# Attention scores with the keys on the partitions, in place of transposed probabilities

### Which function is being tuned?

```python
x = x + 0.5 * ffn(layernorm(x), w_gate, w_up, w_down)      # x: 2 x 2048 x 256, f32
x = x + attention(layernorm(x), Wq, Wk, Wv, Wo)
x = x + 0.5 * ffn(layernorm(x), w_gate, w_up, w_down)      # HIDDEN = 768, silu(gate) * up

def attention(h, Wq, Wk, Wv, Wo):                          # 16 heads, 4 key/value heads, D = 64
    q, k, v = rope(split(h @ Wq)), rope(split(h @ Wk)), split(h @ Wv)
    scores = einsum('bkgqd,bkpd->bkgqp', q, k) * D ** -0.5
    scores = where(causal, scores, -1e30)
    probs = softmax(scores, axis=-1)
    return einsum('bkgqp,bkpd->bkgqd', probs, v) @ Wo
```

### Which lines change?

Scores are computed twice. A first pass, with the queries on the partitions and the rounded keys alone, gives VectorE the row maxima of a tile. VectorE then writes, for each head, the identity matrix scaled by the negative maxima (`diag`). The second pass has the keys on the partitions and the 128 queries of all four heads in the 512 columns: a matmul of ones with `diag` puts the negative maximum of its query into each column, two matmuls add the scores, and on the diagonal one more adds the mask. ScalarE's exponential of that bank is already laid out as the value matmul wants it. GpSimd adds the probabilities of a tile's blocks into one tile of 128 x 512 (`row_acc`), and a matmul with ones sums that over the partitions; VectorE takes the reciprocal. Scores, projections, turns and outputs share one ring of six banks, and the value sums have two banks. Value matmuls follow their scores by one group of four blocks. The rows of `wout` are loaded in the order of heads that the value matmuls now produce.

```diff
-S_BANKS = 5
+RING = 6
 EPS = 1e-5
 DEQUANT = 1.0 / 127.0
 MASKED = -1e30
-P_SLOTS = 9
+P_SLOTS = 17
 STAGE_SLOTS = 4
-ROW_SLOTS = 8
...
+DIAG_SLOTS = 4
+GROUP = 4
+AHEAD = 6
+S_AHEAD = 3
+EARLY = 3
+LEAD = 24
...
+            for t in range(AHEAD, tiles):
+                a = self.start[t] - t - 4
+                tile(t, max(a - 12, 0), max(a - 7.5, 2.5), max(a - 3.5, 5))
+            for u in range(S_AHEAD, tiles):
+                a = self.start[u] - u - 4
+                scores(u, max(a, 0), max(a + u, 2.5))
+            for u in range(tiles):
+                g = (self.start[u + 1] - 1) // GROUP
+                timed.append((GROUP * (g + 2) + 3.9, ("SUM", u)) if u < tiles - 1 else (end + 3.9, ("SUM", u)))
+                if u < tiles - 1:
+                    timed.append((GROUP * (g + 3) + 1.5, ("Y", u)))
+            if which == "body":
+                for t in range(AHEAD):
+                    proj = end - 32 + 4 * t if t < STAGE_SLOTS else end - 10 + 2 * (t - STAGE_SLOTS)
+                    turn = end - 11.5 + t if t < STAGE_SLOTS else end - 2 + t - STAGE_SLOTS
+                    tile(t, proj, proj + 4.5, turn)
+                for u in range(S_AHEAD):
+                    scores(u, end - 7 + 2.6 * u, end - 4.6 + 2.6 * u)
+            timed.sort(key=lambda x: x[0])
+            self.steps = []
+            groups = end // GROUP
+            for g in range(groups + 1):
+                top = GROUP * (g + 1) if g < groups else 1e9
+                mine = [s for at, s in timed if GROUP * g <= at < top and s[0] != "SUM"]
+                sums = [s for at, s in timed if GROUP * g <= at < top and s[0] == "SUM"]
+                n = min(GROUP, end - GROUP * g)
+                for i in range(n):
+                    self.steps.append(("ST", GROUP * g + i))
+                    if GROUP * g + i >= 2:
+                        self.steps.append(("ACC", GROUP * g + i - 2))
+                    self.steps += mine[len(mine) * i // n:len(mine) * (i + 1) // n]
+                if n <= 0:
+                    self.steps += [("ACC", i) for i in range(end - 2, end)]
+                    self.steps += mine
+                if g >= 1:
+                    for i in range(GROUP * (g - 1), min(GROUP * g, end)):
+                        u, j = self.blocks[i]
+                        if j == 0 and u >= 2 and ("SUM", u - 2) not in self.steps:
+                            self.steps.append(("SUM", u - 2))
+                        self.steps.append(("PV", i))
+                        if which == "body" and i == self.start[tiles - 1] + AHEAD - 1:
+                            self.steps.append(("MOVE",))
+                self.steps += [s for s in sums if s not in self.steps]
...
+        self.ring = [s for s in self.steps if s[0] in ("PROJ", "S", "Q", "K", "ST", "Y")]
+        self.ring_no = {s: i for i, s in enumerate(self.ring)}
+        self.emptied, count = {}, {"act": 0, "dve": 0, "exp": 0}
+        for s in self.ring:
+            engine = "exp" if s[0] == "ST" else "act" if s[0] in ("PROJ", "Q", "K") else "dve"
             count[engine] += 1
-            self.t_emptied[s] = count[engine]
+            self.emptied[s] = (engine, count[engine])
         self.n_emptied = count
...
+        diag = sb("diag", [P, DIAG_SLOTS, G, P], F32R)
...
-        score_bank = bank[0:S_BANKS]
-        turn_bank = bank[5:7]
-        attn_bank = bank[7]
-        gate_bank, up_bank, ffn_bank = bank[0:2], bank[2:4], [bank[4], bank[7]]
+        ring_bank = bank[0:RING]
+        turn_bank = attn_bank = bank[6:8]
...
@@ GpSimd @@
+                    elif s[0] == "ACC":
+
+                        i = s[1]
+                        u, j = plan.blocks[i]
+                        if j == 0:
+                            continue
+                        pool.wait_ge(exp_done, count("block", i + 1))
+                        if j == 1:
+                            pool.wait_ge(sum_ready, count("unit", u - 1))
+                        else:
+                            pool.wait_ge(added, count("acc", plan.acc_no[i]))
+                        other = probsT[:, (i - 1) % P_SLOTS, :] if j == 1 else row_acc[:, u % 2, :]
+                        nc.gpsimd.tensor_tensor(row_acc[:, u % 2, :], probsT[:, i % P_SLOTS, :], other, ALU.add).then_inc(added, 1)
...
@@ ScalarE @@
+                    elif s[0] == "ST":
+
+                        i = s[1]
+                        act.wait_ge(ring_ready, count("ring", plan.ring_no[s] + 1))
+                        act.wait_ge(pv_done, count("block", i - P_SLOTS + 1))
+                        act.wait_ge(added, count("acc", plan.adds_until(i - P_SLOTS)) if i != P_SLOTS else count("acc", 0))
+                        if i == P_SLOTS:
+                            act.wait_ge(sum_ready, count("unit", 1))
+                        nc.scalar.activation(probsT[:, i % P_SLOTS, :], ring_bank[plan.bank(s)][:, :], ACT.Exp).then_inc(exp_done, 1)
...
@@ VectorE @@
                     elif s[0] == "S":
+                        _, u, h, c = s
+                        src = ring_bank[plan.bank(s)][:, 0:plan.width(u, c)]
+                        dve.wait_ge(ring_ready, count("ring", plan.ring_no[s] + 1))
+                        if plan.chunks(u) == 1:
+                            nc.vector.tensor_reduce(neg_max[:, u % DIAG_SLOTS, h:h + 1], src, AX_X, ALU.max,
+                                                    negate=True).then_inc(ring_emptied["dve"], 1)
                         else:
+                            nc.vector.tensor_reduce(chunk_max[:, u % 2, h, c:c + 1], src, AX_X, ALU.max).then_inc(ring_emptied["dve"], 1)
+                    elif s[0] == "D":
+
+                        u = s[1]
+                        slot, n = u % DIAG_SLOTS, plan.chunks(u)
+                        dve.wait_ge(ring_emptied["dve"], count("dve", plan.emptied["S", u, G - 1, n - 1][1]))
+                        if n > 1:
+                            nc.vector.tensor_reduce(neg_max[:, slot, :], chunk_max[:, u % 2, :, 0:n], AX_X, ALU.max,
+                                                    negate=True).then_inc(neg_done, 1)
+                            dve.wait_ge(neg_done, count("multi", plan.multi_no[u] + 1))
+                        old = plan.start[(u - DIAG_SLOTS) % TILES + 1] - 1
+                        dve.wait_ge(ring_ready, count("ring", plan.ring_no["ST", old] + 1 if plan.blocks and u != S_AHEAD else 0))
+                        nc.vector.tensor_tensor(diag[:, slot, :, :], ident[:, :].unsqueeze(1).broadcast_to([P, G, P]),
+                                                neg_max[:, slot, :].unsqueeze(2).broadcast_to([P, G, P]), ALU.mult).then_inc(diag_ready, 1)
                     elif s[0] == "SUM":
+                        u = s[1]
+                        dve.wait_ge(sum_ready, count("unit", u + 1))
+                        dve.wait_ge(attn_ready, count("unit", u))
+                        nc.vector.reciprocal(recipT[:, :], attn_bank[u % 2][:, PAIRS * P:2 * PAIRS * P]).then_inc(recip_done, 1)
+                        dve.wait_ge(recip_done, count("unit", u + 1))
+                        dve.wait_ge(pv_done, count("block", plan.start[u + 1]))
+                        dve.wait_ge(ring_ready, count("ring", plan.ring_no["Y", u - 2] + 1 if u >= 2 else 0))
+                        nc.vector.tensor_tensor(attnT[:, u % 2, :], attn_bank[u % 2][:, 0:PAIRS * P], recipT[:, :],
                                                 ALU.mult).then_inc(attn_ready, 1)
...
@@ TensorE @@
                     elif s[0] == "S":
+                        _, u, h, c = s
+                        if h == 0 and c == 0:
+                            key = ("K", max(u, 1))
+                            pe.wait_ge(ring_emptied["act"], count("act", plan.emptied[key][1] if key in plan.emptied and (u < S_AHEAD or u >= AHEAD) else 0))
+                        w, last_chunk = plan.width(u, c), c == plan.chunks(u) - 1
+                        k0, n = plan.first(u, c) * P, max(w, 2 * P)
+                        mb = take_ring_bank(s)
+                        last = nc.tensor.matmul(mb[:, 0:n], queries[:, h, u * P:(u + 1) * P], keys[:, 0, k0:k0 + n],
+                                                start=True, stop=not last_chunk)
+                        if last_chunk:
+                            last = nc.tensor.matmul(mb[:, w - P:w], ident_b[:, :], causal[:, :], start=False, stop=True)
+                        last.then_inc(ring_ready, 1)
+                    elif s[0] == "ST":
+
+                        i = s[1]
+                        u, j = plan.blocks[i]
+                        if j == 0:
+                            pe.wait_ge(diag_ready, count("diag", plan.diag_no[u] + 1 if u >= S_AHEAD else u + 1 - S_AHEAD))
+                        sb_ = take_ring_bank(s)[:, :]
+                        nc.tensor.matmul(sb_, ones_r[:, :], diag[:, u % DIAG_SLOTS, :, :], start=True, stop=False)
                         for part in range(2):
```

(149 more changed lines are left out.)

370 lines of the change are left out of this document (127 added, 243 removed).

### What did one profiled run look like?

How to read it: one execution, slowest core, us unless ns; L and a number is a source line. 1 busy time by engine, 2 the same in 40 slices (tenths; PEclk the granted TensorE clock), 3 DMA queues, 4 the chain that set the end, 5 groups by cost and what they waited for, 6 DMA issues and landing times.

```text
span 2604.8 us, 64141 instructions
## 1 busy us (share of the span) xinstructions
PE 2504.3 (96%) x19940; PEld 1868.6 (72%) x19940; DVE 1573.5 (60%) x3474; ACT 1574.0 (60%) x4307; POOL 486.8 (19%) x789
## 2 busy tenths in 40 slices
PE   6899999999999999999988999999999999999998
PEld 5767776777677777776866777767776777777767
DVE  4666655666466656665555666566665666566654
ACT  4466665666566656665434666656665666566653
POOL 4421003100311021100435210121003110211013
PEclk9999999999999999999999999999999999999999
DMA  4000000000000000000100000000000000000000
GB/s 126 1 2 2 2 2 3 2 2 2 2 2 2 2 2 2 2 2 2 49 18 1 2 2 2 2 3 2 2 2 3 2 2 2 2 2 2 2 1 33
DMA packets 11664, 18.70 MB, mean 7 GB/s; under 512 B 448, under 2 KB 10176, under 8 KB 11328
## 3 DMA queue, kind: packets, MB, share of 16 engines
q1 hardware_dynamic: 8448, 8.39, 1.0%
q0 software_dynamic: 1040, 3.67, 0.5%
q10 hardware_dynamic: 1840, 2.36, 0.3%
HBM read 10.22 MB, written 4.19 MB: 6 GB/s over the span
## 4 chain that ended last, share of the span: by engine, by line
PE 81%; issue 11%; POOL 5%; ACT 1%; DVE 1%; POOLq 0%; DVEq 0%; ACTq 0%
PE bank L1025 23%; PE bank L1042 22%; PE bank L1013 20%; PE bank L989 6%; PE bank L1058 4%; POOL split L509 4%; PE bank L1000 2%; PE bank L1017 1%; PE bank L1050 1%; ACT probs L658 1%; ACT probsT L408 1%; PE bank L927 0%; PE bank L945 0%; POOL rstd L503 0%; POOL stage L534 0%
## 5 line engine op out<-in xcount | busy, mean ns | idle before, releaser
L658 ACT ACTIVATE probs<-bank,neg_max 128x512 f32<-128x512 f32 (+3 forms) x1280 | 798.2, 631 | 340.2 <-DVE neg_max L819 276.4
L816 DVE TENSOR_REDUCE chunk_max<-bank 128x1 f32<-128x512 f32 (+2 forms) x1152 | 712.8, 621 | 416.8 <-PE bank L1013 234.7
L1013 PE MATMUL bank<-split 128*128 128x384 f32 (+2 forms) x2560 | 835.1, 410 | 0.0
L1025 PE MATMUL bank<-ident,probs 128*128 128x128 f32 x4352 | 735.0, 285 | 3.8 <-ACT probsT L408 2.1
L1042 PE MATMUL bank<-probsT,values 128*64 128x128 f32 x8704 | 673.0, 283 | 0.3
L408 ACT COPY probsT<-bank 128x512 f32<-128x512 f32 (+3 forms) x808 | 418.2, 519 | 374.3 <-PE bank L1025 365.7
L1042 PEld LDWEIGHTS bank<-probsT,values 128*64 128x64 f32 x8704 | 456.7, 136 | 214.2 <-issue 186.5
L1025 PEld LDWEIGHTS bank<-ident,probs 128*128 128x128 f32 x4352 | 467.9, 141 | 175.8 <-issue 121.8
L1013 PEld LDWEIGHTS bank<-split 128*128 128x128 f32 x2560 | 397.8, 193 | 26.9 <-ACT probs L658 5.2
L408 DVE COPY probsT<-bank 128x512 f32<-128x512 f32 (+3 forms) x472 | 290.6, 616 | 166.1 <-PE bank L1025 163.9
L527 POOL TENSOR_TENSOR rotated<-rope_a,rope_b 128x320 f32<-128x320 f32 x128 | 110.8, 865 | 829.9 <-DVE rope_b L799 829.9
(11 more groups left out here) (70 smaller groups left out, 1963.9 us busy)
## 6 DMA issues: line engine op xcount, KB each, us to landing
res<-in_L_attn_hidden_states SPq DMA_DIRECT2D x8, 512.0 KB, 3.8
out<-res SPq DMA_DIRECT2D x8, 512.0 KB, 3.0
wqkv<-in_L_attn_Wq POOLq DMA_DIRECT2D x2, 512.0 KB, 9.3
wout<-in_L_attn_Wo POOLq DMA_DIRECT2D x1, 1024.0 KB, 13.7
probsT<-in_L_ffn_w_gate ACTq DMA_DIRECT2D x1, 768.0 KB, 5.1
probsT<-in_L_ffn_w_up ACTq DMA_DIRECT2D x1, 768.0 KB, 12.4
probsT<-in_L_ffn_w_down ACTq DMA_DIRECT2D x1, 768.0 KB, 17.6
cos_t<-rope_cos POOLq DMA_DIRECT2D x1, 512.0 KB, 15.5
```

The lines of the kernel that those rows point to most:

```text
L658: nc.scalar.activation(probs[:, i % P_SLOTS, 0:w], score_bank[plan.s_entry[g, c] % S_BANKS][:, 0:w], ACT.Exp, bias=neg_max[:, g % ROW_SLOT ...
L816: nc.vector.tensor_reduce(chunk_max[:, slot, c:c + 1], src, AX_X, ALU.max).then_inc(max_done, 1)
L1013: last = nc.tensor.matmul(sbk[:, 0:n], queries[:, head, qt * P:(qt + 1) * P], keys[:, part, k0:k0 + n], start=(part == 0), stop=(part == 1 ...
L1025: last = nc.tensor.transpose(tb[:, a * P:(a + 1) * P], probs[:, i % P_SLOTS, a * P:(a + 1) * P], ident[:, :])
```

### How long did it take before?

| | |
|---|---|
| measured time | 2608.16 us, median of 3 (2607.9 to 2608.38) |
| profiled execution, span | 2604.8 us, 64141 instructions |
| PE (TensorE matmul) busy | 2504.3 us, 96%, 19940 instructions |
| PEld (weight load, overlaps PE) | 1868.6 us, 72% |
| DVE (VectorE) | 1573.5 us, 60% |
| ACT (ScalarE) | 1574.0 us, 60% |
| POOL (GpSimd) | 486.8 us, 19% |
| PE busy between 700 and 1000 us | 297.10 of 300.00 us, granted clock 1.00 |

### What was predicted before the run?

TensorE was taken to bound the kernel: 245 us a pass against 278, 264 us less over 8 passes, gave about 2340 us; some 90 us of new waits made it 2430 us, range 2340 to 2545.

### What happened to the run time?

New time over old: 1.0298, so slower.

The changed kernel takes 2685.81 us (median of 4, 2678.81 to 2690.79) against 2608.27 us before: 1.0298 times as long, with an interval of 1.0282 to 1.0314. It is slower by 77.5 us.

What follows compares the result with a forecast made beforehand.

Steps and rivals of the forecast that it cites:

- TensorE bounds the attention: In the attention, TensorE is busy for nearly the whole of every stretch, so the forecast sums its instructions.
- So 33 us a pass, 264 in all, would go if nothing waited: Over 8 passes: 278 us a pass today against 245 after the change, giving about 2340 us.
- one cycle of full-width chunks: Today's block: eight value instructions (0.59 us), four transposes (0.41) and two score matmuls (0.64), together 1.64 us.
- The side of after: TensorE's needs per pass after the change: scores 92 us, extra score pass 31, masks 12, values 60, sums about 8, changes of kind about 12.
- The unchanged part (projections, turns, output) at 30 us a pass: Projections, turns of queries and keys, and output on TensorE, unchanged by the edit, at about 30 us a pass.
- the sum for today, 278 us: TensorE's pass before the change: 223 + 12 for partial chunks + 10 + 33 = 278 us.
- 512-column matmuls at 0.227 us: Back-to-back score-like matmuls on TensorE cost 0.227 us each; three a block make 408 x 0.227 = 92 us a pass.
- The changes of kind, now once for four blocks: TensorE's switches between instruction kinds cost about 0.15 to 0.2 us each, about 12 us a pass after the change.
- GpSimd's additions at 1.30 us: 120 additions a pass on GpSimd take 156 us, with its present 36 about 192 of 245: nearly full.
- the stated danger: Additions take 2.2 us beside VectorE, GpSimd needs 300 us a pass, time about 2780 us; slower by over 0.2% had 0.10.
- I allow 11 us of new waits a pass, some 90 us: New waits from one ring of banks for everything and GpSimd's additions in order, 11 us a pass, some 90 us.
- VectorE loses work: ScalarE and VectorE lose transposes' copies and stay below TensorE; no size given.

### Why was the prediction wrong?

The prediction was 2430 us (2340 to 2545), 0.88 for faster; the kernel took 2685.81 us and is slower by 77.5 us. The main cause of its being slower is a wait that the prediction did not see: in each pass TensorE stands still four times for about 2.6 us, 84.1 us in all, until VectorE has made the reciprocal of a 128 x 256 tile (1.76 us) and the product (0.42 us) of the tile that used the bank before. Output matmuls wait another 32.7 us for the same product, and the clock falls around these stretches. Idle time and the half clock together cost 172 us more than before, and the change took only 92 us of work from TensorE. Taking three of the four sum matmuls of a pass, and the output of its first tile, to an earlier place in the step list, with nothing left out, gave 2587.82 us, 98 us less and faster than the 2606.73 us of the kernel before. Replacing the reciprocal by a copy, which leaves the division out, gave 2571.85 us, both together 2532.22 us.

Two steps of the prediction failed, and of the 256 us between forecast and measurement the first is the larger share. The work saved was put at 264 us and was 92: 172 us. Waits were put at 90 us and the clock at nothing, and together they were 172: 82 us.

Point by point:

- **TensorE bounds the attention: right, and still so in the dense part.** From 480 to 700 us it is busy for 218.4 of 220 us after the change. In the first 60 us of the same pass it is not.
- **"So 33 us a pass, 264 in all, would go if nothing waited": wrong; the whole work fell by 92 us.** The failed step is the price of what is replaced, as it is today. It was taken from one cycle of full-width chunks (1.64 us a block, 1784 in all), and partial chunks, masks and the few turned row sums were put on top, 200 us: 1984 in all. The whole trace gives, for scores, transposes, values, masks and row sums, 669.8 + 453.0 + 611.9 + 50.8 + 38.5 = 1824.0 us: 1735 for the blocks' scores, transposes and values, partial chunks included, and 89 for the rest. This side was 160 us too high. The side of after was 63 us too low: forecast 215 us a pass, 1720 in all; measured 838.4 for the second scores (1088 x 0.305 + 2176 x 0.233), 318.3 for the extra score pass, 51.1 for masks, 504.0 for values, 71.2 for sums, together 1783.0. So the replaced work fell by 41 us, not 264. Three 512-column matmuls a block and an extra score pass (1157 us) take the place of two score matmuls and four transposes a block (1123 us), at nearly the same price.
- **The unchanged part (projections, turns, output) at 30 us a pass: undersized in both kernels.** It measured 350 us before, 44 a pass, and 300 after. This hid the error above: the sum for today, 278 us, equals the period of a pass before the change (TensorE's wait at a pass's end comes at 405.7 and again at 684.2 us), with one part too high and the other too low. The other 50 of the 92 us saved are this part's, and were not forecast.
- **512-column matmuls at 0.227 us: right.** Leaving the 1088 maxima matmuls out on top of both edits saved 0.221 us of work each.
- **"The changes of kind, now once for four blocks", 12 us a pass: undersized.** Score matmuls are 0.23 us behind their like and 0.34 behind value matmuls, an excess of 0.11 where the prediction had 0.15 to 0.2. But they also stand behind the masks of the extra score pass (0.31), output matmuls (0.42) and other kinds. All score matmuls together took 1157 us, 173 more than the 984 that the bare prices gave, and the values 24 more than 480: 197 us for changes of kind against 96. The masks, 51 us against 96, made up for a part.
- **GpSimd's additions at 1.30 us, and the stated danger that VectorE beside them makes them 2.2 us: the mean was right, and the danger came only in a small part.** They took 1297 ns. Cutting 840 of 960 additions to 64 columns halved GpSimd's busy time and left 2667.11 us, 19 us less. The Trainium skill, page "GPSIMD Engine Reference", section "1. Specifications", lists its SBUF interfaces as shared with VectorE, with contention when VectorE reads two SBUF inputs or runs in a two-port mode. This trace agrees for one instruction of VectorE, the product that writes `diag` from two SBUF inputs. It takes 0.68 to 0.69 us when GpSimd does nothing beside it and up to 1.63 when it does, and additions beside it take up to 1.73 us against 1.31 at most elsewhere. The mean of the additions, with VectorE busy for 56% of the span, hardly moved.
- **"I allow 11 us of new waits a pass, some 90 us": the size fell short and the kind was missed.** Idle time grew by 113.7 us and the loss to the clock by 58.4, together 172 us, or 21.5 a pass. I expected them in the ring and in the additions. They came from the chain sum, reciprocal, product, which the prediction does not lay out against the step list, though the diff has it: sums of tile u - 2 are put directly ahead of tile u's first value matmul, which needs the bank that the product reads. "VectorE loses work" was a statement on its total (1573.5 to 1512.6 us); a new operation of 1.76 us in a chain was not priced.
- **The clock was left out of the sum.** TensorE was at 1.2 GHz for 61 us before and for 206 us after, in 11 and 36 stretches. It fell after the waits at a pass's end and among the short ones of the first tiles; with three sums earlier the time at 1.2 GHz was 135 us, with both edits 115. The Trainium skill, page "TensorE: Matmul & The Clock Gate", section "What's actually happening", says that "the default state is throttled, and activity releases the throttle". The trace agrees: the granted clock was 0.57 in the 12 us behind the waits at a pass's end, and 0.99 from 480 to 700 us, where TensorE was busy for 218.4 of 220 us.

With most of the new waits taken away, both edits still leave 2532 us and not the 2430 forecast. TensorE's work is then 2369 us, some 150 more than a saving of 264 us would have left, while idle time and clock, 149 us, are some 50 less than the forecast allows: what is left of the miss is the overcounted saving. The one wait left at each pass's start and those at its end were not moved, so what they would give stays open.

### What carries over to other kernels?

When TensorE is the limit, price both sides of an exchange from sums over a whole period of the trace, group by group, until they close on its length; here one cycle of the widest tiles overstated what was there by 49 us, and the terms put on top of it by 111. Then look at every place in the new order where the busy engine hands over to another one and needs the answer in its next instruction: here 2.6 us, four times a pass, decided the sign, and moving three of the four hand-overs one group of instructions earlier took those waits away without touching the work. An operation that grows from 4 columns to 256 has to be priced anew, even on an engine that has room.

### What did the runs show that was not expected?

The reciprocal of 128 x 256 f32 from a bank took 1757 ns, 4.1 times a copy of the same shape and source (425 ns), and 178 ns for four columns. The Trainium skill, page "VectorE: DVE Perf Modes", section "First, the fixed hardware budget", says that the engine's reciprocal uses iterative divide operations with a repeat count of 8. That it takes four times a copy's time fits this; no run here shows that this is the reason.

VectorE's product of identity and maxima took 0.68 us or more than twice that, by what GpSimd did. Timelines of DVE and POOL after the change:

```profile
412.58 1.63 DVE L760 TENSOR_TENSOR diag<-ident,neg_max 128x512 fp32r<-128x512 f32 x1
432.15 0.68 DVE L760 TENSOR_TENSOR diag<-ident,neg_max 128x512 fp32r<-128x512 f32 x1
```

```profile
409.69 5.64 POOL L493 TENSOR_TENSOR work<-work 128x512 f32<-128x512 f32 x4
428.71 0.87 POOL L469 TENSOR_TENSOR rotated<-rope_a,rope_b 128x320 f32<-128x320 f32 x1 [13.38 <-DVE rope_b L736]
433.94 0.72 POOL L476 TENSOR_TENSOR stage<-rotated,stage 128x256 fp32r<-128x256 f32 x1 [4.36 <-ACT stage L579]
```

Over the whole trace the 54 products with no instruction of GpSimd beside them took 0.68 to 0.69 us, the other 74 took 0.69 to 1.63. TensorE was hardly held up by it here: the trace puts 5.7 us of waits, ahead of two weight loads, down to this product.

Short waits cost more than their sum in idle time. With the division left out, idle time fell by 62 us, yet the kernel gained 114: 38 us came from the clock, and 15 from TensorE's work, which is not explained.

The unchanged matmuls became cheaper by 50 us: the turns of queries and keys from 116 to 90 ns each, the output from 227 to 192 ns, the projections from 282 to 261 ns. Why is not settled; that they stand among score matmuls more often now, and less among f32 ones, was not tried by itself.
